# Ln and Exp on ScalarE in place of powers on POOL in a retention layer, with Silu between two table phases

**Profile.** One profiled execution on the slowest core, in us unless ns is written; L12 is line 12 of the kernel. 1 busy time (PEld: TensorE's weight loads), 2 busy tenths in 40 slices (PEclk: granted clock), 3 DMA queues, 4 the chain that ended last, 5 costly groups with the idle time before them and its releaser, 6 DMA issues.

```text
span 93.9 us, 2293 instructions; the slowest of 8 cores (93.0 to 93.9 us)
## 1 busy us (share of the span) xinstructions
PE 75.6 (80%) x840; PEld 60.1 (64%) x840; DVE 55.7 (59%) x161; ACT 47.6 (51%) x127; POOL 62.6 (67%) x78
## 2 busy tenths in 40 slices
PE   5994895368997999999995999999699739975330
PEld 5984782347895997878792887897466527531100
DVE  0055795906499683566328458765577485787830
ACT  5004622274646646769383394795776614645210
POOL 1777889244743000762999958999999999996500
PEclk9999999999999999999999999999999996699755
DMA  0698775669995000000000000000000011022031
GB/s 2 106 288 193 187 244 116 142 142 230 326 285 241 24 0 0 7 0 0 10 0 0 7 0 0 10 0 0 0 7 0 0 56 56 0 85 69 30 106 56
DMA packets 4075, 7.10 MB, mean 76 GB/s; under 512 B 736, under 2 KB 3040, under 8 KB 3936
## 3 DMA queue, kind: packets, MB, share of 16 engines
q1 hardware_dynamic: 3680, 5.91, 22.5%
q0 software_dynamic: 384, 1.05, 4.9%
HBM read 5.91 MB, written 1.05 MB: 74 GB/s over the span
## 4 chain that ended last, share of the span: by engine, by line
PE 47%; POOL 18%; DMA 11%; issue 8%; DVE 7%; ACT 4%; POOLq 0%; DVEq 0%
PE bank_o L733 6%; POOL h L341 5%; DMA h<-in_table,ids_sb 5%; PE bank_qk L625 5%; PE bank_s L685 5%; DMA wg_sb<-in_w_g 5%; PE bank_qkt L663 4%; PE bank_y L707 3%; PE bank_s L651 3%; POOL y_rstd L375 3%; PE bank_y L696 3%; PE bank_qk L630 3%; POOL h L397 2%; PE bank_s L640 2%; POOL yg L391 2%
## 5 line engine op out<-in xcount | busy, mean ns | idle before, releaser
L375 POOL TENSOR_TENSOR y_rstd<-y_var,half_neg 128x8 f32<-128x8 f32 x8 | 13.4, 1682 | 2.2 <-DVE y_var L512 2.2
L359 POOL TENSOR_SCALAR_AFFINE_SELECT sT<-sT 128x512 f32<-128x512 f32 x8 | 5.1, 635 | 11.4 <-ACT sT L834 11.4
L354 POOL TENSOR_TENSOR qk_rot<-rot_cos,rot_sin 128x512 f32<-128x512 f32 x8 | 10.2, 1278 | 3.2 <-DVE rot_sin L487 3.2
L341 POOL DMA_INDIRECT h<-in_table,ids_sb x8 | 8.4, 1045 | 3.5 <-DMA ids_sb<-in_ids 1.8
L764 PE MATMUL bank_qkt<-zeros 128*128 128x128 f32 x50 | 8.7, 349 | 2.4 <-DMA ident<-in_ident 1.3
L764 PEld LDWEIGHTS bank_qkt<-zeros 128*128 128x128 f32 x50 | 8.3, 260 | 2.6 <-DMA ident<-in_ident 1.5
L733 PE MATMUL bank_o<-wo_sb,zT 128*128 128x257 f32 x32 | 9.3, 417 | 0.4 <-DVE zT L524 0.3
L815 ACT ACTIVATE xhat<-h,shift_sb,rstd_sb 128x256 f32<-128x256 f32 x8 | 4.8, 602 | 8.0 <-DVE shift_sb L472 8.0
L859 ACT COPY rstd_wide<-y_rstd 128x256 f32<-128x256 f32 x8 | 3.2, 406 | 9.4 <-POOL y_rstd L375 9.4
L495 DVE TENSOR_TENSOR sT<-bank_s,causal 128x256 f32<-128x256 f32 x16 | 6.0, 417 | 2.6 <-PE bank_s L685 2.5
L733 PEld LDWEIGHTS bank_o<-wo_sb,zT 128*128 128x128 f32 x32 | 6.0, 210 | 1.6 <-issue 0.9
(11 more groups left out here) (93 smaller groups left out, 203.7 us busy)
## 6 DMA issues: line engine op xcount, KB each, us to landing
rot_sb<-in_rot_t SPq DMA_DIRECT2D x1, 1536.0 KB, 12.4
out<-res SPq DMA_DIRECT2D x8, 128.0 KB, 1.7
w_sb<-in_w_qkv SPq DMA_DIRECT2D x3, 256.0 KB, 4.5
rot_sb<-in_rot_t SPq DMA_DIRECT2D x2, 384.0 KB, 4.9
rot_sb<-in_rot_t SPq DMA_DIRECT2D x1, 768.0 KB, 7.8
wg_sb<-in_w_g SPq DMA_DIRECT2D x1, 256.0 KB, 4.3
wo_sb<-in_w_o SPq DMA_DIRECT2D x1, 256.0 KB, 8.4
rhs_sb<-in_rhs SPq DMA_DIRECT2D x1, 256.0 KB, 8.7
```

The source lines that it names most:

```text
L341: pool.indirect_dma_start(h0[:, t, :], None, table, bass.IndirectOffsetOnAxis(ap=ids_sb[:, t:t + 1], axis=0))\
L354: nc.gpsimd.tensor_tensor(qk_rot[:, t % QK_RING, :], rot_cos[:, t % RING, :], rot_sin[:, t % RING, :], ALU.add).then_inc(rot_added, 1)
L375: nc.gpsimd.tensor_tensor(y_rstd[:, t % RING, :], y_var[:, t % RING, :], half_neg[:, :], ALU.pow)\
```

**Starting point.**

| what | before |
|---|---|
| time, median of 3 | 96.57 us |
| the profiled execution | 95.75 us, span of its slowest core 93.9 us |
| TensorE matmul (PE) busy | 75.6 us, 80% |
| VectorE (DVE) busy | 55.7 us, 59% |
| ScalarE (ACT) busy | 47.6 us, 51% |
| GpSimd (POOL) busy | 62.6 us, 67% |
| PE busy in 30-40, 40-50, 50-60, 60-70, 70-80 us | 10.00, 10.00, 8.85, 9.25, 7.66 us |
| POOL busy in the same stretches | 1.90, 7.33, 8.39, 9.66, 9.83 us |
| granted TensorE clock to 70 us, 70-80, 80-94 us | 1.00, 0.90, 0.74 of full |
| one table load of ScalarE | 1283 ns |

**Computes.**

```
h   = concat(token_table[x], category_table[x])          # 8 x 1024 x 256, float32
X   = (h - mean(h)) / sqrt(var(h) + 1e-5)                 # layernorm 1
Q   = xpos(X W_Q);  K = xpos(X W_K, downscale);  V = X W_V     # 8 heads of 32
Y   = ((Q K^T) * gamma^(n-m), causal) V                   # retention
Yn  = (Y - mean(Y)) / sqrt(var(Y) + 1e-5) per head * gn_weight + gn_bias
g   = X W_G;  g = g * sigmoid(g)                          # Silu
h   = h + (g * Yn) W_O
X2  = layernorm(h)                                        # layernorm 2
h   = h + int8(X2) @ int8(rhs) * scales                   # int8 product, scale per row and column
```

**Modification.**

- The three families of powers (norm 1, head norm, norm 2) leave POOL. Each becomes a Ln with the epsilon as bias and an Exp with scale -0.5 on ScalarE. Ln and Exp stand in another table than Silu, so the tables are loaded by hand: logs, Silu (all eight gates between), logs again.
- The head variance is computed wide: one matmul with a 128x128 block matrix of 1/32 gives the mean of squares of each head already at all its positions, in the other half of `bank_y`. The widening copy and the spread transposes go.
- y is no longer copied out of PSUM: VectorE scales it there, by weight and 1/deviation (`scale_y`), and then adds the bias and multiplies by the gate (`gate_y`). POOL's gating product, ScalarE's `weigh_y` and `bias_gate` go. `recall` and `retain` of tile t wait for `scale_y` of tile t-1.
- The q and k weights are loaded ahead of the v weights. Two masking products of VectorE become one. The lists of steps are made anew, with four more warm-up matmuls.

```diff
     "tensor": """
-        warm_up 8  warm_up 9  warm_up 10  project_qk 0  project_qk_rest 0  project_v 0  transpose_x 1  project_qk 1
...
-        update 1  scores 0  return_rhs 0  transpose_qk 2  project_qk 5  scores 1  retain 0  update 2
-        project_qk_rest 5  scores 2  recall 1  retain 1  transpose_qk 3  variance 0  project_qk 6  variance 1
...
+        transpose_x 0  warm_up 8  warm_up 9  warm_up 10  project_qk 0  project_qk_rest 0  transpose_x 1  warm_up 101
+        project_v 0  warm_up 102  warm_up 103  project_v 1  transpose_x 2  project_qk 1  project_qk_rest 1  update 0
+        transpose_x 3  transpose_qk 0  project_v 2  project_qk 2  scores 0  transpose_qk 1  project_qk_rest 2
+        transpose_x 4  gate_product 0  project_v 3  gate_product 1  project_qk 3  gate_product 2  project_qk_rest 3
+        transpose_x 5  gate_product 3  transpose_qk 2  update 1  transpose_x 6  gate_product 4  retain 0
+        transpose_x 7  gate_product 5  project_qk 4  gate_product 6  project_qk_rest 4  transpose_qk 3
+        gate_product 7  variance 0  update 2  scores 1  project_qk 5  project_qk_rest 5  transpose_qk 4  scores 2
+        update 3  recall 1  retain 1  scores 3  variance 1  project_qk 6  project_qk_rest 6  project_v 4  recall 2
+        retain 2  update 4  scores 4  variance 2  output 0  transpose_qk 5  project_v 5  recall 3  retain 3
...
     "scalar": """
+        high_weights 0  log_var1 0  rstd1 0  normalise1 0  log_var1 1  rstd1 1  split_high 0  high_weights 1
...
+        normalise1 4  copy_scores 0  load_silu 0  gate 0  copy_qk 1  normalise1 5  gate 1  normalise1 6
+        split_high 4  gate 2  split_high 5  gate 3  normalise1 7  split_high 6  gate 4  split_high 7  gate 5
+        copy_qk 2  gate 6  copy_v 3  square_y 0  copy_qk 3  gate 7  load_logs 0  copy_scores 1  log_variance 0
...
     "gpsimd": """
+        gather 0  gather 1  gather 2  gather 3  gather 4  gather 5  gather 6  gather 7  add_rotated 0  split_gate 0
...
@@ sync @@
-            sp.dma_start(w_sb[:, :, V_CUT], w_qkv[:, :, V_CUT]).then_inc(loaded_v, 16)
             for cut in (slice(0, D), slice(D, 2 * D)):
                 sp.dma_start(w_sb[:, :, cut], w_qkv[:, :, cut]).then_inc(loaded_qk, 16)
             sp.dma_start(ident[:, :], ident_d).then_inc(loaded_ident, 16)
...
             load_rot(0)
+            sp.dma_start(w_sb[:, :, V_CUT], w_qkv[:, :, V_CUT]).then_inc(loaded_v, 16)
...
@@ gpsimd @@
-            def rstd_y(t):
-                after(y_var_done, t + 1)
-                after(rstd_widened, t - RING + 1)
-                nc.gpsimd.tensor_tensor(y_rstd[:, t % RING, :], y_var[:, t % RING, :], half_neg[:, :], ALU.pow)\
-                  .then_inc(y_rstd_done, 1)
...
-            def gate_y(t):
-                after(yw_done, t + 1)
-                after(gate_done, 2 * (t // 2) + 2)
-                after(yn_done, t - RING + 1)
-                nc.gpsimd.tensor_tensor(yg[:, t % RING, :].rearrange("p (g n) -> p g n", n=P), yw[:, t % RING, :, :],
-                                        gates[:, t // 2, :, t % 2, :], ALU.mult).then_inc(yg_done, 1)
@@ vector @@
             def scale_y(t):
-                dve.wait_ge(rstd_spread, t + 1)
-                after(yg_done, t + 1)
-                nc.vector.tensor_tensor(yn[:, t % RING, :], yg[:, t % RING, :], ps_rstd, ALU.mult).then_inc(yn_done, 1)
...
+                after(loaded_late, 16 * LATE_LOADS)
+                dve.wait_ge(y_rstd_done, t + 1)
+                for g in range(HG):
+                    nc.vector.scalar_tensor_tensor(yn[:, t % RING, g, :], bank_y[:, g * P:g * P + P], gn_sb[:, g:g + 1],
+                                                   y_rstd[:, t % RING, g, :], ALU.mult, ALU.mult).then_inc(yn_done, 1)
+
+            def gate_y(t):
+                after(gate_done, 2 * (t // 2) + 2)
+                after(out_done, t - RING + 1)
+                for g in range(HG):
+                    dve.wait_ge(yn_done, 2 * t + g + 1)
+                    ins = nc.vector.scalar_tensor_tensor(zT[:, t % RING, g, :], yn[:, t % RING, g, :],
+                                                         gn_sb[:, HG + g:HG + g + 1], gates[:, t // 2, g, t % 2, :],
+                                                         ALU.add, ALU.mult)
+                ins.then_inc(z_done, 1)
@@ tensor @@
             def recall(t):
                 bank_y_read()
+                after(yn_done, 2 * t)
...
             def retain(t):
                 bank_y_read()
+                after(yn_done, 2 * t)
...
             def variance(t):
                 after(loaded_late, 16 * LATE_LOADS)
-                bank_o_read()
+                bank_y_read()
                 pe.wait_ge(y2_done, t + 1)
-                for g in range(HG):
-                    ins = pe.matmul(ps_var[:, g * HPG:g * HPG + HPG], y2[:, t % RING, g * P:g * P + P],
-                                    cols_sb[:, 2 * HG:], start=True, stop=True)
-                ins.then_inc(var_done, 1)
-
-            def spread(t):
-                bank_y_read()
-                pe.wait_ge(rstd_widened, t + 1)
-                for g in range(HG):
-                    wide = rstd_wide[:, t % RING, g * HPG:g * HPG + HPG, :].rearrange("p h d -> p (h d)")
-                    ins = pe.transpose(ps_rstd[:, g * P:g * P + P], wide, ident[:, :])
-                ins.then_inc(rstd_spread, 1)
+                pe.matmul(ps_var, head_mean[:, :], y2[:, t % RING, :], start=True, stop=True).then_inc(var_done, 1)
@@ scalar @@
+            def log_variance(t):
+                act.wait_ge(var_done, t + 1)
+                nc.scalar.activation(ln_var[:, t % RING, :], ps_var, ACT.Ln, bias=eps_col[:, :]).then_inc(ln_done, 1)
+
+            def y_rstd_step(t):
+                act.wait_ge(ln_done, t + 1)
+                after(yn_done, 2 * (t - RING + 1))
+                nc.scalar.activation(y_rstd[:, t % RING, :, :].rearrange("p g n -> p (g n)"), ln_var[:, t % RING, :],
+                                     ACT.Exp, scale=-0.5).then_inc(y_rstd_done, 1)
...
+            def load_silu(_):
+                nc.scalar.preload_act_table_set("silu_and_others")
+
+            def load_logs(_):
+                nc.scalar.preload_act_table_set("natural_log_exp_and_others")
```

More of the change, by code:

```diff
@@ L48 @@
-        transpose_x 7  project_v 6  gate_product 4  project_v 7  project_qk 4  transpose_qk 1  project_qk_rest 4
-        update 1  scores 0  return_rhs 0  transpose_qk 2  project_qk 5  scores 1  retain 0  update 2
-        project_qk_rest 5  scores 2  recall 1  retain 1  transpose_qk 3  variance 0  project_qk 6  variance 1
-        scores 3  recall 2  retain 2  update 3  transpose_qk 4  gate_product 5  spread 0  variance 2
-        project_qk_rest 6  recall 3  scores 4  update 4  retain 3  transpose_qk 5  output 0  gate_product 6
@@ L53 @@
[L53 to L57, removed]
@@ L58 @@
-        output 7  transpose_q 6  ffn 5  ffn 6  transpose_q 7  ffn 7""",
-    "vector": """
[L60 to L75, removed]
@@ L76 @@
-    "scalar": """
[L77 to L89, removed]
@@ new lines @@
+        transpose_x 7  gate_product 5  project_qk 4  gate_product 6  project_qk_rest 4  transpose_qk 3
+        gate_product 7  variance 0  update 2  scores 1  project_qk 5  project_qk_rest 5  transpose_qk 4  scores 2
+        update 3  recall 1  retain 1  scores 3  variance 1  project_qk 6  project_qk_rest 6  project_v 4  recall 2
+        retain 2  update 4  scores 4  variance 2  output 0  transpose_qk 5  project_v 5  recall 3  retain 3
+        output 1  variance 3  transpose_qk 6  project_qk 7  scores 5  recall 4  retain 4  update 5
@@ new lines @@
+        project_qk_rest 7  variance 4  project_v 6  output 2  scores 6  recall 5  update 6  retain 5  output 3
+        variance 5  transpose_q 0  project_v 7  output 4  transpose_q 1  recall 6  retain 6  transpose_qk 7
+        transpose_q 2  return_rhs 0  scores 7  variance 6  ffn 0  output 5  ffn 1  recall 7  transpose_q 3  retain 7
+        ffn 2  output 6  transpose_q 4  variance 7  ffn 3  transpose_q 5  ffn 4  output 7  transpose_q 6  ffn 5
+        ffn 6  transpose_q 7  ffn 7""",
+    "vector": """
+        split_weights 0  stats1 0  aggregate1 0  stats1 1  shift1 0  aggregate1 1  centre_v 0  split_low 0  shift1 1
+        stats1 2  stats1 3  split_weights 1  aggregate1 2  aggregate1 3  stats1 4  split_low 1  shift1 2  rotate 0
+        aggregate1 4  stats1 5  stats1 6  aggregate1 5  split_low 2  stats1 7  aggregate1 6  rotate 1  split_low 3
+        aggregate1 7  shift1 3  add_state 0  copy_masked 0  shift1 4  rotate 2  split_low 4  split_low 5  rotate 3
+        split_low 6  centre_o 0  split_low 7  add_state 1  rotate 4  copy_masked 1  add_state 2  scale_y 0
+        copy_masked 2  rotate 5  gate_y 0  add_state 3  copy_masked 3  scale_y 1  rotate 6  gate_y 1  add_state 4
+        quantise_rhs 0  scale_y 2  residual 0  copy_masked 4  row_maximum 0  residual 1  gate_y 2  scale_y 3
```

(79 more changed lines are left out.)

103 lines of the change are left out of this document (25 added, 78 removed).

**Forecast.** The prediction took TensorE to bound the kernel from 30 to 60 us and POOL from 66 to 81.66 us. Its terms, -4.4 + 0.6 - 3 - 1.5 + 1.5 + 0.5, gave -6.3 us, about 90.3 us; it predicted 90.0 us, range 86.0 to 94.5.

**After the run.** The kernel now needs 4.1% less time.

The kernel takes 92.76 us after the change (91.92 to 93.40, 4 runs) against 96.60 us before: ratio 0.959, 95% interval 0.949 to 0.970. That is 3.8 us less, where 6.6 us less were forecast. The profiled execution after took 92.46 us, its cores 88.5 to 90.7 us. In some executions the cores of one die are granted a lower clock and take longer; the medians in this document are over all executions, and single cores that kept the full clock are compared where a difference could come from that.

What follows compares the result with a forecast made beforehand.

Steps and rivals of the forecast that it cites:

- POOL leaves the path: Powers (13.4 us for the eight wide ones) and gating product (6.1 us) leave POOL, which falls from 62.6 to about 35 us.
- POOL paces the kernel from 66 us to the last output projection at 81.66 us: Late stretch before the change: the chain of waits goes twice through a POOL power, 1.27 and 1.61 us.
- TensorE saves 4.4 us by the sixteen transposes of the spread: TensorE: sixteen transposes at 0.27 us each go, 4.4 us less; wider variance matmuls add about 0.6 us.
- 3 us of TensorE's idle time between 50 and 80 us come back: TensorE between 50 and 80 us: of 4.2 us idle before the change, 3 us were expected back.
- 1.5 us from the first normalisations: Early part: the first normalisations no longer queue behind gathers on POOL, a gain of 1.5 us.
- The round that keeps y in PSUM until it is scaled costs 1.5 us by queueing: Retain to next tile's recall: about 4 us with hand-offs, mostly fitting in 4.6 us; in-order queues cost perhaps 1.5 us.
- The feared case, 98.5 us by a stretched round: Queueing on ScalarE and VectorE stretches the round from 4 to 6 us; kernel about 98.5 us; slower given 0.10.
- VectorE and ScalarE stay near their sums: Busy time of VectorE and ScalarE: claimed to stay near their sums, with no term in the forecast's total.
- Two more table loads cost 0.5 us: ScalarE: the second and third table load, 1.3 us each, cost about 0.5 us on the path.

**Why the gain is 3.8 us and not 6.6 us.**

The main cause of the gain is that the powers of -0.5 left POOL. With every power in the kernel before replaced by a short product, and nothing else changed, it took 89.66 us against 96.25 us: they held 6.6 us. The largest part found of what the whole change lost of that again is VectorE's. It took over the gating from POOL, and it scales and gates y in four half-width operations per tile with the norm's weight and bias (10.8 us busy against 8.8 us for the steps they replaced). This work stands in the chain of waits behind the last retain, the last matmuls of the retention. With two plain full-width products per tile in its place the kernel after took 90.59 us, 2.2 us less than the change's 92.76 us. Some of that is the clock: between cores that kept the full clock up to 82.5 us the stretch from the last retain to the end is 1.4 to 1.9 us shorter. That run leaves out weight and bias, so it prices the work and is no free gain. Of the 2.8 us lost, 0.6 to 1.4 us are not assigned.

The prediction said 90.0 us, in a range of 86.0 to 94.5 us that held the time. Its terms, one by one:

- *POOL leaves the path.* Right: it was busy 62.6 us and is busy 35.3 us, and it is gone from the chain, of which it held 18%. With eight powers of 1.68 us and eight products of 0.61 us put back on POOL, where nobody waits for them, the kernel took 94.37 us, 1.6 us more. So what queues behind a long operation counts too; how the 6.6 us divide between that and the powers' own place in the chain stays open, as this was measured in the new order of steps.
- *POOL paces the kernel from 66 us to the last output projection at 81.66 us, with two powers in the chain.* The projection at 81.66 us is that of the seventh tile; the last one began at 83.92 us on the same core. The two powers, 2.9 us in all, were less than half of what the powers held: with them short, the stretch from the first to the last retain alone fell from 32.1 to 29.9 us, most of which the prediction held to be TensorE's.
- *TensorE saves 4.4 us by the sixteen transposes of the spread (two per tile, which laid the deviations out beside y), and spends 0.6 us on wider variance matmuls.* This is the step that missed by most, by size: the prediction multiplied 16 by the recorded 0.27 us. The records of one stream overlap. In the chain of waits of the kernel before, core 1, the two transposes of a tile took 0.22 us together at the full clock, and the variance matmuls 0.34 us (start us, us, what):

```profile
62.20 0.22 PE bank_y L725 x2
62.42 0.34 PE bank_o L716 x4
```

  So the spread cost 8 x 0.22 = 1.8 us, and the variance rose from 0.34 to 0.43 us or more a tile. The net saving is about 1.0 us and not 3.8. An experiment shows the same: 28 more float32 matmul instructions between the first and the last retain, recorded with 0.27 us each, lengthened that stretch by 2.7 us, 0.10 us each. The Trainium skill, "TensorE: Matmul & The Clock Gate", section "Back-to-back issue gap", gives about 81 ns for each matmul of 128 columns in a stream of weight loads and matmuls; the trace agrees in kind, with 96 ns for each of these float32 instructions.
- *3 us of TensorE's idle time between 50 and 80 us come back.* Too much: it was 4.2 us on the slowest core before and is 3.2 us after on the core with the highest mean clock. The waits behind POOL became waits behind VectorE's dequantisation and scaling (1.9 and 0.9 us in TensorE's list of waits).
- *1.5 us from the first normalisations.* Not shown. The first retain begins some 6 us earlier, by the new order of steps, but the last one begins 0.9 to 3.1 us later core by core (72.6 to 75.3 us against 71.1 to 72.5 us), with two more output projections done by then. With the v weights loaded first again the time was 93.04 us, and with their centring put off 93.09 us. The load order does count for some cores: with the v weights first the slowest of cores 4 to 7 took 86.4 to 88.2 us, 2 to 3 us less than after the change, while cores 0 to 3 stayed at 90.9 to 91.7 us and set the time.
- *The round that keeps y in PSUM until it is scaled costs 1.5 us by queueing.* No cost shows. Without the eight Ln, each 0.48 us in that round, the kernel took 92.66 us and needed the same 40.5 us from the first to the last retain. The feared case, 98.5 us by a stretched round, did not come near.
- *VectorE and ScalarE stay near their sums.* By sum they do (VectorE 55.7 and 56.8 us, ScalarE 47.6 and 51.7 us). But the sum hid the place: VectorE's share of the chain rose from 7% to 16%, and with lighter scaling and gating on it the kernel took 2.2 us less.
- *Two more table loads cost 0.5 us.* On the path they cost nothing that shows: the switch back to the logs stood at 37.47 us, in a stretch where TensorE was busy without a gap (5.00 of 5.00 us from 35 to 40 us). Here is that switch on ScalarE, core 2 after: start us, us, what.

```profile
37.07 0.38 ACT L794 ACTIVATE gates<-bank_s 128x256 f32<-128x256 f32 x1
37.47 1.28 ACT L839 ACT_TABLE_LOAD   x1
38.76 0.59 ACT L789 COPY sT<-bank_s 128x512 f32<-128x512 f32 x1
```

  The Trainium skill, "ScalarE: Activation LUTs", section "What ACT_TABLE_LOAD costs", gives 1283 ns for the load and 1380 ns of drain beside it. The 1283 ns agree; the drain does not show here, as the next operation starts 0.01 us behind the load and the load 0.02 us behind the last gate. The measurement decides: 1.3 us per switch in this kernel.

The forecast summed to -6.3 us and the kernel gained 3.8. Two wrong terms were gains too large (TensorE by 2.8 us, idle time by 2), one gain (1.5 us from the start) is not shown, and two were costs too large (the round by 1.5, the tables by 0.5). What the runs leave of these terms is 2.0 us of the measured 3.8, so the sum does not close: the powers had no term of their own, nor had VectorE's place in the tail. That the time fell inside the range owes something to errors that cancelled, and to a wide range.

What stays open is how much the clock's behaviour before 20 us costs. Seven of eight cores showed 0.50 to 0.80 in some stretches of 2.5 us from 10 to 20 us after the change, and the eighth, with 1.00 throughout, was the fastest, 88.5 against up to 90.7 us. But with eight more matmuls in TensorE's early gap, cores 1 and 5 had 1.00 throughout and took 89.7 and 89.1 us, within the 88.2 to 89.9 us of the others, so the clock was not separated from the arrival of the loads.

**What to carry to other kernels.**

When an engine is packed, price an instruction by what it adds to the chain of waits, not by its recorded duration: for these 128x128 float32 matmuls on TensorE the two differed by a factor of 2.8. When work leaves one engine, ask which engine inherits it and whether that one paces the last stretch. Here a relief of 6.6 us shrank to 3.8 us, and 1.4 to 2.2 us of the loss were found with the heir, VectorE, in the tail. And before bundling a relief with a new order of work, try the relief alone with the costly operation made cheap in place: it showed at once how much there was to have.

**What the runs showed of the hardware.**

- Two products by a scalar per partition, 128x256 float32 on VectorE with both ends in SBUF, took 0.80 and 1.37 us while POOL was masking scores and adding the rotated parts (48.5 to 50.6 us on core 2; 2.09 or 2.10 us for the pair on every core). They took 0.35 us each in the two kernels where they ran with POOL idle, the one before and the one after with this step put back to its old place. In the timeline of core 2 after (start us, us, what):

```profile
48.51 2.09 DVE L412 TENSOR_SCALAR rq_t<-rhs_sb,rq_inv 128x256 f32<-128x256 f32 x2
48.53 0.63 POOL L348 TENSOR_SCALAR_AFFINE_SELECT sT<-sT 128x512 f32<-128x512 f32 x1 [2.79 <-ACT sT L789]
...
49.14 1.32 POOL L343 TENSOR_TENSOR qk_rot<-rot_cos,rot_sin 128x512 f32<-128x512 f32 x1
```

  POOL's own operations took their usual time (0.63 and 1.29 us mean). The Trainium skill, "Advanced Engine Details and Errata", section "Mode Summary", says that VectorE's second port to SBUF is shared with GpSimd, and that GpSimd's instructions and VectorE's two-port ones interfere or block each other. The trace agrees for VectorE's side, with a factor of 2.3 to 3.9, and shows no loss on POOL's.
- A power of 128x8 elements on POOL took 1.68 us, a product of the same size 0.23 us.
- A Ln that reads PSUM and has a bias tile took 475 ns for 128x256, an Exp from SBUF without one 418 ns, and the Exp that read PSUM in place of both, without a bias tile, 385 ns.
